# Projecting 144 tokens of attention early, heads added in PSUM, in an eight-core macaron layer

### What is the reference?

```python
def ffn(x, W_r, W_k, W_v, mu_r, mu_k):
    x_prev = jnp.concatenate([jnp.zeros((B, 1, C), x.dtype), x[:, :-1, :]], axis=1)
    xr = mu_r * x + (1.0 - mu_r) * x_prev
    xk = mu_k * x + (1.0 - mu_k) * x_prev
    r = jax.nn.sigmoid(jnp.einsum('btc,dc->btd', xr, W_r))
    k = jnp.einsum('btc,dc->btd', xk, W_k)
    return r * jnp.einsum('btc,dc->btd', jnp.square(jax.nn.relu(k)), W_v)
...
    a = jnp.einsum('nhtd,nhsd->nhts', q, k) / math.sqrt(q.shape[3])
    a = jnp.where(causal_forbidden[None, None], -jnp.inf, a)
    a = jax.nn.softmax(a, axis=3)
    y = jnp.einsum('nhts,nhsd->nthd', a, v).reshape(a.shape[0], t, -1)
    return y @ w_o
...
    x = x + 0.5 * ffn(layernorm(x), W_r, W_k, W_v, mu_r, mu_k)
    x = x + attn(layernorm(x), w_q, w_k, w_v, w_o)
    x = x + 0.5 * ffn(layernorm(x), W_r, W_k, W_v, mu_r, mu_k)
```

### What does the change do?

The first 128 own tokens and the 16 neighbours, 144 in all, leave `oproj`. Each of their groups sends its 16 rows of denominators over the DMA queue to 16 partitions, where VectorE inverts them, back to one row, and from there to all 128 partitions; VectorE multiplies the weighted sums by them (`inverse`, `divide`). Then TensorE projects all 144 tokens at once with the channels on the partitions, and adds the 16 heads in one PSUM bank (`early`); ScalarE copies that out, two transposes turn it back (`back`), and VectorE adds it to `xo` and `xe`. The last 128 own tokens go as before, with reciprocals as steps of their own. In the last stage the small addition of eps moves from GpSimd to VectorE, and the first matmul of K no longer waits for ScalarE's second copy. The second half of the first slab and `mu` are asked for by ScalarE's queue, not SyncE's. The lists of steps of all five engines are in a new order; the filler matmuls go from 58 to 45.

```diff
-WARM = [15, 2, 3, 6, 4, 3, 11, 2, 3, 3, 3, 3]
+WARM = [13, 2, 3, 4, 3, 3, 4, 3, 2, 2, 3, 3]
...
-LAST_TILE_START = 3 * OP_USES - sum(heads[0] >= HH for heads in OP_HEADS)
-OP_TILES = (0, 2, 1)
+LAST_HEADS_START = sum(heads[0] < HH for heads in OP_HEADS)
+EARLY = [m for m, g in enumerate(GROUPS) if g == JOINED or g[1] <= HR]
+EARLY_TOKENS = HR * OWN + NB
+EARLY_PARTS = 4
+EARLY_LINES = 4
+EARLY_BANK = 7
...
-        scores oproj oproj av scores scores av av scores av scores av av scores scores av av scores scores
-        av av scores scores av scores av av av av av oproj oproj oproj oproj warm T1 warm warm R K warm T1
-        warm K V R V
...
+        scores scores av oproj scores scores av av oproj av av scores scores av early scores scores
+        early av scores scores av av scores early av early scores av scores back av av av av av oproj
+        oproj oproj oproj warm T1 K warm V warm T1 R K R V
     """,
...
-            for half in range(2):
-                sp.dma_start(xk[:, 2 * half:2 * half + 2, :], x_slab[:, 2 * half:2 * half + 2, :])\
-                    .then_inc(d_half[half], 16)
-            sp.dma_start(mus[:, :], mu).then_inc(d_mu, 16)
+            sp.dma_start(xk[:, 0:2, :], x_slab[:, 0:2, :]).then_inc(d_half[0], 16)
             sp.dma_start(wf[:, :, :], w_ffn).then_inc(d_wf, 16)
...
+                elif step == "sums":
+
+                    sp.wait_ge(s_z, EARLY[n] + 1)
+                    sp.dma_start(den_h[:, n, 0:early_width(n)], zq[0:1, :, early_tokens(n)]).then_inc(d_den[n], 16)
+                elif step == "line":
+
+                    sp.wait_ge(s_inv, n + 1)
+                    if n >= EARLY_LINES:
+                        sp.wait_ge(d_all[n - EARLY_LINES], 16)
+                    width = early_width(n)
+                    line = inv_row[0:1, n % EARLY_LINES, 0:H * width].rearrange("o (h t) -> o h t", t=width)
+                    sp.dma_start(line, inv_h[:, n, 0:width]).then_inc(d_inv[n], 16)
+                elif step == "spread":
+
+                    sp.wait_ge(d_inv[n], 16)
+                    wait(sp, s_norm, n - 1)
+                    width = H * early_width(n)
+                    sp.dma_start(inv_all[:, n % 2, 0:width], inv_row[0:1, n % EARLY_LINES, None, 0:width].to_broadcast([1, C, width]))\
+                        .then_inc(d_all[n], 16)
...
+                        if n in END_JOBS and step == "R":
+                            pe.wait_ge(s_xb, n - END_JOBS[0] + 1)
                         now, before = (xkT[:, 1 + job_columns(n).start:1 + job_columns(n).stop], xkT[:, job_columns(n)]) \
                             if n in KEY_JOBS else \
                             [x3[:, n - END_JOBS[0], i, :] for i in range(2)]
                         parts = [(now, wmix[:, w, 0, :]), (before, wmix[:, w, 1, :])]
                     if step == "K":
                         for i, (x, wt) in enumerate(parts):
+                            if n in END_JOBS and i == 1:
+                                pe.wait_ge(s_xb, n - END_JOBS[0] + 1)
                             mm = pe.matmul(bank[:, 0:width], wt, x, start=i == 0, stop=i == len(parts) - 1)
...
+                elif step == "early":
+
+                    per = H // EARLY_PARTS
+                    if n == 0:
+                        take(EARLY_BANK, s_eo, 1)
+                        pe.wait_ge(s_Mev, FOLDS)
+                        pe.wait_ge(s_norm, len(EARLY))
+                    for h in range(per * n, per * n + per):
+                        mm = pe.matmul(ps[:, EARLY_BANK, 0:EARLY_TOKENS], fo[:, h, 0:C], zq[:, h, :],
+                                       start=h == 0, stop=h == H - 1)
+                    if n == EARLY_PARTS - 1:
+                        mm.then_inc(s_ep, 1)
+                elif step == "back":
+
+                    bank = take(EARLY_BANK, s_early, 2)
+                    pe.wait_ge(s_eo, 1)
+                    pe.transpose(bank[:, 0:C], eo[:, 0:HR * OWN], ident[:, :])
+                    pe.transpose(bank[0:NB, C:2 * C], eo[:, HR * OWN:EARLY_TOKENS], ident[:, :]).then_inc(s_eb, 1)
                 elif step == "oproj":
 
-                    t = OP_TILES[n // OP_USES]
-                    heads = op_heads(n)
-                    bank = take(op_bank(n), s_acc, SUMS * (n // OP_USES) + heads[-1] + 1)
-                    if n == LAST_TILE_START:
+                    heads = OP_HEADS[n]
+                    bank = take(op_bank(n), s_acc, heads[-1] + 1)
+                    if n == LAST_HEADS_START:
                         pe.wait_ge(s_z_first, 1)
                     else:
                         pe.wait_ge(s_z, weighted_sums(n) + 1)
                     pe.wait_ge(s_Mev, FOLDS)
                     for i, h in enumerate(heads):
-                        left = ze[:, h:h + TB // NB, :].rearrange("c h r -> c (h r)") if t == 2 else zo[:, t, h, :]
-                        mm = pe.matmul(bank[0:left.shape[1], i * MW:(i + 1) * MW], left, fo[:, h, :],
-                                       start=True, stop=True)
+                        mm = pe.matmul(bank[:, i * MW:(i + 1) * MW], zo[:, h, :], fo[:, h, :], start=True, stop=True)
                     mm.then_inc(s_op, 1)
...
+            act.dma_start(xk[:, 2:4, :], x_slab[:, 2:4, :]).then_inc(d_half[1], 16)
+            act.dma_start(mus[:, :], mu).then_inc(d_mu, 16)
             act.wait_ge(s_set, SET_ALL)
             act.activation(warm[:, :], minus_half[:, 0:1], ACT.Exp)
...
-                        act.activation(x3[:, half, 0, :], bank[:, 0:TB], ACT.Copy)
+                        act.activation(x3[:, half, 0, :], bank[:, 0:TB], ACT.Copy).then_inc(s_xT, 1)
                         before = x3[:, :, 1, :].rearrange("c h (r p) -> c h r p", p=OWN)
                         mm = act.activation(before[:, half, :, 1:], bank[:, 0:TB].rearrange(
                             "c (r p) -> c r p", p=OWN)[:, :, :-1], ACT.Copy)
                         if half == 0:
                             mm = act.activation(before[:, :, :, 0], bank[:, TB:TB + NB].rearrange(
                                 "c (h r) -> c h r", h=2), ACT.Copy)
-                        mm.then_inc(s_xT, 1)
+                        mm.then_inc(s_xb, 1)
...
-                    to = zo[:, half, g[2]:g[3], :].rearrange("c h (r p) -> c r h p", p=OWN)[:, r:r + g[1] - g[0], :, :]
+                    to = (zo if half else zq)[:, g[2]:g[3], :].rearrange("c h (r p) -> c r h p", p=OWN)\
+                        [:, r:r + g[1] - g[0], :, :]
...
+                elif step == "early":
+                    act.wait_ge(s_ep, 1)
+                    act.activation(eo[:, 0:EARLY_TOKENS], ps[:, EARLY_BANK, 0:EARLY_TOKENS], ACT.Copy).then_inc(s_eo, 1)
...
-                        dve.wait_ge(s_acc, SUMS * (2 if n == END_JOBS[0] else 3))
+                        dve.wait_ge(*((s_early, 2) if n == END_JOBS[0] else (s_acc, SUMS)))
...
+                    if n in END_JOBS:
+                        dve.wait_ge(s_mv[kind], n + 1)
+                        for i in range(len(tiles)):
+                            rows = tiles[i][0].shape[0]
+                            mm = dve.tensor_scalar(ve[0:rows, k, n, i:i + 1], mv[0:rows, k, n, i, 1:2], EPS, None, ALU.add)
+                        mm.then_inc(s_ve[kind], 1)
...
+                elif step == "inverse":
+
+                    dve.wait_ge(d_den[n], 16)
+                    width = early_width(n)
+                    if GROUPS[EARLY[n]] == JOINED:
+                        dve.tensor_scalar(den_h[:, n, 0:width], den_h[:, n, 0:width], TINY, None, ALU.max)\
+                            .then_inc(s_some, 1)
+                        dve.wait_ge(s_some, 1)
+                    dve.reciprocal(inv_h[:, n, 0:width], den_h[:, n, 0:width]).then_inc(s_inv, 1)
+                elif step == "divide":
+
+                    dve.wait_ge(d_all[n], 16)
+                    width = early_width(n)
+                    z = zq[:, :, early_tokens(n)]
+                    by = inv_all[:, n % 2, 0:H * width].rearrange("c (h t) -> c h t", t=width)
+                    dve.tensor_tensor(z, z, by, ALU.mult).then_inc(s_norm, 1)
+                elif step == "early":
+
+                    dve.wait_ge(s_eb, 1)
+                    for job in KEY_JOBS:
+                        dve.wait_ge(d_own[job], 16 * (KEY_BLOCKS[job][1] - KEY_BLOCKS[job][0] + 1))
+                    dve.tensor_tensor(xo[:, 0, :], xo[:, 0, :], ps[:, EARLY_BANK, 0:C], ALU.add).then_inc(s_early, 1)
+                    dve.tensor_tensor(xe[:, :], xe[:, :], ps[0:NB, EARLY_BANK, C:2 * C], ALU.add).then_inc(s_early, 1)
+                elif step == "recip":
+
+                    heads = OP_HEADS[n]
+                    sums = ps[:, op_bank(n), 0:len(heads) * MW].rearrange("p (h m) -> p h m", m=MW)[:, :, C]
+                    dve.wait_ge(s_op, n + 1)
+                    dve.reciprocal(rz[:, heads[0]:heads[-1] + 1], sums).then_inc(s_rz, 1)
                 elif step == "oproj":
 
-
-                    t = OP_TILES[n // OP_USES]
```

(154 more changed lines are left out.)

18 lines of the change are left out of this document (removed).

### What does the profiler show before the change?

One profiled execution on the slowest core, in us unless ns is written; L12 is line 12 of the kernel. 1 busy time (PEld: TensorE's weight loads), 2 busy tenths in 40 slices (PEclk: granted clock), 3 DMA queues, 4 the chain that ended last, 5 costly groups with the idle time before them and its releaser, 6 DMA issues.

```text
span 195.6 us, 3988 instructions; the slowest of 8 cores (192.1 to 195.6 us)
## 1 busy us (share of the span) xinstructions
PE 187.4 (96%) x1087; PEld 153.5 (78%) x1087; DVE 153.7 (79%) x473; ACT 119.6 (61%) x293; POOL 89.9 (46%) x139
## 2 busy tenths in 40 slices
PE   7799995999999999999999999999999999999994
PEld 2377765788888888788888887889998888899953
DVE  0586888799988978999989986969689968648662
ACT  3357772246598868755367657586679258768423
POOL 6269744022466276432365325334363227756310
PEclk9999998899999999999999999999999999999999
DMA  4980000000000000000000000000000000000000
GB/s 72 328 278 12 7 0 0 0 7 0 0 5 8 0 0 3 0 0 7 0 0 0 0 3 0 9 7 3 2 0 3 0 2 0 3 0 2 3 0 27
DMA packets 2352, 3.88 MB, mean 20 GB/s; under 512 B 750, under 2 KB 1692, under 8 KB 2076
## 3 DMA queue, kind: packets, MB, share of 16 engines
q1 hardware_dynamic: 2332, 3.63, 6.2%
HBM read 3.35 MB, written 0.13 MB: 18 GB/s over the span
## 4 chain that ended last, share of the span: by engine, by line
PE 89%; DVE 3%; DMA 2%; issue 2%; ACT 1%; POOL 1%; POOLq 0%; SPq 0%
PE ps L575 9%; PE ps L599 9%; PE ps L614 9%; PE ps L610 9%; PE ps L611 9%; PE ps L601 9%; PE ps L600 9%; PE ps L563 6%; PE ps L628 5%; PE ps L522 3%; PE ps L529 3%; PE ps L489 3%; PE ps L517 3%; PE ps L553 2%; DMA xk<-x_slab 2%
## 5 line engine op out<-in xcount | busy, mean ns | idle before, releaser
L1005 POOL TENSOR_TENSOR p_parts<-prob,p_parts 128x192 fp32r<-128x192 f32 (+9 forms) x88 | 59.8, 682 | 70.0 <-ACT p_parts L735 69.3
L734 ACT ACTIVATE prob<-ps 128x512 f32<-128x512 f32 (+8 forms) x88 | 46.2, 525 | 36.1 <-PE ps L601 14.6
L869 DVE TENSOR_REDUCE most<-ps 128x1 f32<-128x512 f32 (+3 forms) x86 | 51.6, 612 | 5.9 <-PE ps L575 4.4
L735 ACT ACTIVATE p_parts<-ps 128x512 fp32r<-128x512 f32 (+8 forms) x88 | 46.2, 525 | 0.0
L895 DVE TENSOR_TENSOR p_parts<-prob,p_parts 128x320 fp32r<-128x320 f32 (+8 forms) x76 | 32.9, 447 | 10.1 <-ACT p_parts L735 9.8
L599 PE MATMUL ps<-qh,xh 128*128 128x512 f32 (+8 forms) x88 | 32.2, 366 | 0.0
L610 PE MATMUL ps<-p_parts,vh 128*128 128x512 f32 (+8 forms) x88 | 31.8, 362 | 0.0
L611 PE MATMUL ps<-p_parts,vl 128*128 128x512 f32 (+8 forms) x88 | 31.3, 356 | 0.0
L614 PE MATMUL ps<-p_parts,vh 128*128 128x512 f32 (+8 forms) x88 | 31.3, 355 | 0.0
L601 PE MATMUL ps<-ql,xh 128*128 128x512 f32 (+8 forms) x88 | 31.2, 355 | 0.0
L600 PE MATMUL ps<-qh,xl 128*128 128x512 f32 (+8 forms) x88 | 31.1, 354 | 0.0
(11 more groups left out here) (118 smaller groups left out, 267.7 us busy)
## 6 DMA issues: line engine op xcount, KB each, us to landing
wqk<-w_qk SPq DMA_DIRECT2D x1, 1024.0 KB, 9.6
wvo<-w_vo SPq DMA_DIRECT2D x1, 1024.0 KB, 11.6
xk<-x_slab SPq DMA_DIRECT2D x3, 256.0 KB, 5.0
xk<-x_slab SPq DMA_DIRECT2D x2, 128.0 KB, 3.3
xo<-xk SPq DMA_DIRECT2D x16, 8.0 KB
wf<-w_ffn SPq DMA_DIRECT2D x1, 192.0 KB, 4.2
y<-xo SPq DMA_DIRECT2D x2, 64.0 KB, 1.6
qh<-mrow SPq DMA_DIRECT2D x7, 2.0 KB
```

What stands on the lines that cost most here:

```text
L734: act.activation(prob[:, n % NE, off:end], bank, ACT.Exp, scale=SCALE)
L735: act.activation(ph[:, n % NP, off:end], bank, ACT.Exp, scale=SCALE).then_inc(s_ex, 1)
L869: dve.tensor_reduce(most[:, m % 2, tile, part:part + 1], ps[:, mx_bank((step, n)), 0:keys], AX.X, ALU.max).then_inc(s_rd, 1)
L1005: pool.tensor_tensor(pl[tile], prob[whole], ph[tile].bitcast(F32), ALU.subtract).then_inc(s_pp, 1)
```

### How long did it take before?

| what | value |
|---|---|
| timed runs, us | 195.81, 199.02, 213.03 (median 199.02) |
| profiled execution: span of the slowest core, us | 195.6 |
| spans of the eight cores in it, us | 192.1 to 195.6 |
| TensorE busy | 187.4 us (96%), 1087 instructions |
| VectorE busy | 153.7 us (79%), 473 instructions |
| ScalarE busy | 119.6 us (61%), 293 instructions |
| GpSimd busy | 89.9 us (46%), 139 instructions |
| share of TensorE in the chain of waits | 89% |
| VectorE, DMA, no visible cause in the chain | 3%, 2%, 2% |
| mean granted TensorE clock, by core | 0.991 to 1.000 of full |

### What happened to the run time?

The kernel now needs 12.3% more time.

The change made the kernel slower. Four timed executions took 219.52 to 222.83 us, median 221.78; the kernel before, in four beside them, had a median of 198.07 us. The ratio is 1.123, 95% interval 1.111 to 1.135: about 24 us are lost where 5 were to be gained. An execution's time lies some 2 us above its longest span.

What follows compares the result with a forecast made beforehand. TensorE was taken as the bound, busy 187.4 of 195.6 us and 89% of the chain of waits. Gains of 2.9, 1.3, 0.3 and 0.5 us made 5.0 off 195.8 us: 191 us predicted, range 187.5 to 196.

Steps and rivals of the forecast that it cites:

- the normalizer's three transfers per group have a whole group of work to hide behind: Denominator transfers of each early group in attention: hidden behind a group of work, so no time was counted for them.
- it is not the engine that ends the wait, so I count nothing for it: VectorE loses 34 sums of 0.34 us and gains five divisions; counted as no change in time.
- 2.9 us net for TensorE's projections: Output projections on TensorE: 32 heads removed save 7.1 us; 16 matmuls (4.0 us) and two transposes at 0.11 us are added.
- The total of 5.0 us: Whole kernel: gain summed from projections 2.9, fillers 1.3, first slab 0.3 and last-stage handovers 0.5 us.
- the fillers: Ahead of the attention's end 12 filler matmuls go, 0.216 us each, 2.6 us; half counted as gain, 1.3 us.
- the handovers: Last feed-forward stage: shorter handovers give 0.5 us.
- The 0.3 us for the first slab: Kernel start: the slab's second half no longer queues behind the first on SyncE, so its landing at 5.35 us gains 0.3 us.
- 195.8 us: Base from which the gain was taken off: the lowest of the timed runs of the kernel before.
- The way to the other side that was named: Fewer fillers: another 10 us at half clock costs 5 us, new fixed orders add waits of 2 us or so; 198 us.

### Why was the prediction wrong?

**The main cause.** The changed kernel sends the inverted denominators from one partition to all 128 by a transfer that reads 128 times out of that one partition. Such a spread of 256 KB took 11.3 us, which is 23 GB/s, and four of them (the last of half the size, 6.4 us) stood one after the other behind 150 us. Both the last group's row of maxima, in the same queue, and VectorE's divisions, between the steps of attention, waited for them; TensorE stood still for 18.5 us and ran at a lowered clock afterwards. With the same bytes read out of 128 partitions, and all else kept, the spread took 2.4 us and the kernel went from 1.123 to 0.989 of the kernel before. The Trainium skill, "SBUF — State Buffer", section "Door 1: The DMA port swizzle (why `[64,N]` ≈ `[32,N]`)", says that DMA bandwidth follows how many of 16 ports the partitions reach, 27.2 GB/s each; an estimate from that page for 256 KB out of one port is 9.6 us, and the measured 11.3 us lie a little above it. The spread of 256 KB took 4.85 us longer than that of 128 KB, so the bytes by themselves went at 27 GB/s here, an estimate from the two durations.

**Point by point.**

- The step that failed was the clause that "the normalizer's three transfers per group have a whole group of work to hide behind". It counted requests and never priced the third transfer by its source. Besides, SyncE's list keeps four of the five spreads until the joined group's sums are there, at 150 us: three times 11.3 and once 6.4 us, 40 us of transfers, for the 36 us or so of attention that follow that point in the kernel before. The sum was short by a wait of about 20 us on the path that sets the end. With the broadcasts kept and only asked for earlier the kernel still took 1.040 of the time before: the late place made about six tenths of the loss, the slow transfer the rest.
- Of VectorE the prediction said that "it is not the engine that ends the wait, so I count nothing for it", which failed for the same reason. It has less to do (149.5 after, 153.7 us before), but the divisions stand in the order of its list. With the last row of maxima moved to ScalarE's queue, which took TensorE's 18.5 us stop away, VectorE waited 26.9 us for spreads, and the kernel still took 1.113 of the time before.
- In the 2.9 us net for TensorE's projections the added work was well sized: four heads over 144 columns hold the chain for 0.98 us at the full clock (three of the four batches; the first, at a lowered clock, took 1.25 us), which makes 3.9 us for 16, against 4.0 predicted. What the projections give alone no run shows.
- The total of 5.0 us came out once the spread was fast, but only on cores at full clock, and in part by luck, as two of its terms were mis-sized (see the fillers and the handovers below). The whole change then gave 1.1% (0.6 to 1.5%), about 2.1 us. Over the executions that were compared, cores with a mean granted clock of 1.00 took 188.6 us in median (8 readings) against 193.7 us before (50 readings), 5.1 us less; the median of all cores fell from 194.2 to 190.2 us, and the slowest core, which is the metric, only from 195.7 to 193.1 us. The granted clock of that slowest core was 0.98, where it had been 0.99 to 1.00 before.
- The 0.3 us for the first slab, whose second half was to land earlier when another queue asked for it, has the wrong sign in the traces. With both halves in one queue VectorE began on the first half at 3.2 to 3.5 us on every core, and had the second at 4.1 to 5.8 us. With two queues the first came at 4.5 to 7.0 us. But with fast spreads, giving the slab back to SyncE's queue changed 0.989 to 0.990 of the time before, which these runs can't tell from nothing.
- The fillers were miscounted: ahead of the attention's end 7 go (44 before, 37 after), not 12, and 6 more go behind it. At 0.216 us each that is 1.5 us, not 2.6, and half of it 0.8 us, not 1.3. Their effect was not tested by itself. On the slowest core the granted clock dipped in the first 60 us (0.91, 0.96 and 0.87 in stretches of 20 us) and the copy of the joined group's sums came 1.4 us later than on the slowest core before; in the median of the eight cores it came 2.2 us earlier (143.6 against 145.8 us).
- The handovers of the last stage gave 0.2 us on the slowest cores, not the 0.5 expected: from the end of the last matmul of attention to the end of the last addition it took 10.0 us before and 9.8 us after.
- The sum started from 195.8 us, the lowest of three timed runs. The kernel before took 198.07 us in median beside the changed one and 197.78 us beside the experiments, so the base was about 2 us low.
- The way to the other side that was named, a clock lowered by fewer fillers and waits of 2 us, giving 198 us, does not explain the loss. The clock of 0.62 came after TensorE had stopped, and with fast spreads the same fillers stood in a kernel that was faster than before. But a clock lowered on the slowest core, 0.98 there, stands beside a gain of 2.6 us where cores at full clock gained 5.1. With fast spreads and the slab asked for as before it was still 0.98 in five of seven executions; whether the fewer fillers or the new order of steps lower it was not tested.

### What carries over to other kernels?

Price a transfer by its source as well as its bytes: a broadcast out of one SBUF partition ran here at 23 GB/s, and took five times as long as the same bytes out of 128 partitions. Look at what stands behind it, in its queue and in the list of the engine that waits for it; moving one of the two waiters away gave back nothing clear of the noise (1.113 against 1.123 of the time before). Where a small transfer releases the critical engine, keep it ahead of every long one in its queue.

### What did the runs show that was not expected?

A queue with a spread in flight holds back even the asking: in the changed kernel the requests at 165.14 and 171.92 us took SyncE 6.72 and 9.78 us, and two at 152.97 us 7.38 us together, where a request with no spread in flight took 0.4 to 0.8 us. With the same bytes read out of 128 partitions none behind 85 us took more than 0.7 us. Where ScalarE's queue asked for the last row of maxima, at 156.48 us with a spread in flight, the request took 1.17 us; the DMA engines were idle (share 0.00) from 160 us until the next spread was asked for at 161.48 us, so the row had landed by then, and the scores started at 163.33 us. The Trainium skill, "DMA: Bandwidth & Descriptors", section "🔬 Queues, rings and completion order", says that each DMA engine takes turns between its queues; whether the row went between the spread's packets or behind them, no run here shows.

With the two halves of the first slab asked for by two queues, both landed together and later, instead of one after the other: the first data came 1 to 4 us later on every core. SyncE's next loads were asked for 0.9 us earlier by the same edit, so whether the two queues or those loads delay it was not separated.
